# Layer 0 attention rewritten: two heads in the row halves of TensorE, all heads resident, one planned order

**Profile.** The page is one execution under the profiler, slowest core; times in us unless marked ns, Lnnn a source line. Parts: engine busy times, 40 slices in busy tenths (PEclk is TensorE's granted clock), DMA queues, the critical chain, the costliest instruction groups (busy, mean ns, idle before and its releaser), DMA issues. The chain is left out here.

```text
span 449.0 us, 6418 instructions; the slowest of 8 cores (439.8 to 449.0 us)
## 1 busy us (share of the span) xinstructions
PE 398.2 (89%) x2338; PEld 262.2 (58%) x2338; DVE 312.8 (70%) x572; ACT 228.9 (51%) x367; POOL 114.9 (26%) x147
## 2 busy tenths in 40 slices
PE   3398795999999999999989989949999999999987
PEld 3276653564555555544768867735655655564576
DVE  4845493676487387744576676853999999998673
ACT  4135102465555565588445663627646555667512
POOL 4900020000100000000007620313755645667300
PEclk8589786799999999999999999978999999999999
DMA  7027982005702700001019203660536367343010
GB/s 176 28 94 194 240 135 73 0 2 73 145 2 37 108 5 0 4 13 59 1 38 353 82 1 79 151 172 14 131 79 152 78 197 167 84 99 81 24 49 23
DMA packets 23195, 38.67 MB, mean 86 GB/s; under 512 B 3992, under 2 KB 10904, under 8 KB 23036
## 3 DMA queue, kind: packets, MB, share of 16 engines
q1 hardware_dynamic: 23164, 38.27, 35.5%
HBM read 21.08 MB, written 4.92 MB: 58 GB/s over the span
## 5 line engine op out<-in xcount | busy, mean ns | idle before, releaser
L510 DVE TENSOR_REDUCE a_part_max<-psum 128x1 f32<-128x512 f32 (+3 forms) x152 | 92.5, 657 | 47.5 <-PE psum L678 33.5
L633 ACT ACTIVATE a_probs<-psum 128x512 f32<-128x512 f32 (+1 forms) x152 | 82.8, 577 | 55.3 <-PE psum L706 23.0
L674 PE MATMUL psum<-a_k,a_q 128*128 128x512 f32 (+3 forms) x192 | 72.8, 434 | 6.2 <-DMA a_k<-key_scratch 5.5
L706 PE MATMUL psum<-a_q,a_k 128*128 128x512 f32 (+3 forms) x192 | 70.2, 413 | 4.0 <-DMA a_q<-a_max_low 3.9
L1281 ACT ACTIVATE arena<-psum 128x896 f32<-128x896 f32 (+4 forms) x48 | 38.9, 810 | 48.7 <-PE psum L1550 48.1
L1247 POOL TENSOR_TENSOR arena<-arena,keep_sb 128x128 f32<-128x128 f32 x64 | 50.7, 810 | 32.1 <-ACT arena L1303 32.1
L674 PEld LDWEIGHTS psum<-a_k,a_q 128*128 128x128 f32 x192 | 40.4, 215 | 28.5 <-DVE a_part_max L510 19.2
L1371 DVE TENSOR_TENSOR arena<-arena 128x896 f32<-128x896 f32 (+6 forms) x52 | 48.2, 928 | 3.5 <-PE psum L1571 1.2
L706 PEld LDWEIGHTS psum<-a_q,a_k 128*128 128x128 f32 x192 | 37.8, 200 | 16.4 <-ACT a_probs L633 8.9
L1549 PE MATMUL psum<-queries,keys_hh 128*128 128x512 f32 (+4 forms) x96 | 37.0, 390 | 7.8 <-DMA queries<-a_q_low 7.0
L1571 PE MATMUL psum<-arena,a_values 128*64 128x512 f32 (+7 forms) x256 | 41.1, 424 | 1.1 <-POOL arena L1247 1.0
(11 more groups left out here) (197 smaller groups left out, 708.2 us busy)
## 6 DMA issues: line engine op xcount, KB each, us to landing
keys_hh<-a_k_high SPq DMA_DIRECT2D x26, 128.0 KB, 2.4
queries<-a_q_high SPq DMA_DIRECT2D x26, 128.0 KB, 2.4
a_q<-query_scratch SPq DMA_DIRECT2D x24, 128.0 KB
a_k<-key_scratch SPq DMA_DIRECT2D x24, 128.0 KB
a_raw<-w SPq DMA_DIRECT2D x3, 768.0 KB, 4.6
key_scratch<-a_probs SPq DMA_DIRECT2D x8, 256.0 KB, 6.0
arena<-wq SPq DMA_DIRECT2D x1, 2048.0 KB, 12.7
a_wo<-wo SPq DMA_DIRECT2D x8, 256.0 KB, 3.3
```

Source lines behind the costliest of these rows:

```text
L510: nc.vector.reduce_max(part_max[:, h:h + many, qb, s], bank[:, 0:many * width].rearrange("p (h n) -> p h n", h=many), AXIS.X).then_inc(sma ...
L633: nc.scalar.activation(probs[:, kb % 2, h:h + many, q0:q1], score_bank(n, many, q1 - q0), ACT.Exp, scale=HD0 ** -0.5).then_inc(exps_done, 1)
L674: last = nc.tensor.matmul(to, q3[quad % 2][:, h, qb * P:qb * P + P], k3[quad % 2][:, h, 512 * s:512 * s + width], start=True, stop=not dia ...
L706: last = nc.tensor.matmul(to, k3[quad % 2][:, h, kb * P:kb * P + P], q3[quad % 2][:, h, q0:q1], start=True, stop=not diagonal)
```

**Starting point.**

- Time, median of 3 runs: 449.0 us (447.76 to 449.63)
- Profiled execution: 450.76 us, span 449.0 us (slowest core)
- TensorE matmul busy: 398.2 us (89%)
- VectorE busy: 312.8 us (70%)
- ScalarE busy: 228.9 us (51%)
- GpSimd busy: 114.9 us (26%)
- TensorE, 0 to 20 us: 6.30 us busy, granted clock 0.71
- TensorE, 60 to 80 us: 14.29 us busy, granted clock 0.66
- TensorE, 100 to 120 us: 19.61 us busy, granted clock 1.00

**Reference program.**

```python
x = x + attn0(layernorm(x))           # the change acts here
x = x + ternary_ffn(layernorm(x))
x = x + attn1(layernorm(x))           # RoPE, ALiBi, tanh cap, 32 heads, 8 groups
x = x + expert_ffn(layernorm(x))

def attn0(x):                         # H = 16 heads, HD = 16, S = 1024
    q, k, v = x @ wq.T, x @ wk.T, x @ wv.T      # split into heads
    scores = where(causal, q @ k^T / sqrt(HD), -inf)
    out = softmax(scores) @ v
    return out @ wo.T
```

**Change tried.** The function of layer 0 attention is written anew; the layers after it are the same. Heads are paired: one head of a pair lies in rows 0 to 49 and the other in rows 64 to 113 of one tile, and their score matmuls are issued one after the other on 64-row halves, into two banks. The tiles hold all 16 heads. The head parts are moved from SBUF to SBUF by one DMA per head and block row, with no DRAM scratch. Projections are plain fp32 matmuls, with no split of x or of the weights. The work is cut into 8 units (a quad and a half of the query rows), and one function plans, at build time, a common order of projections, maxima, couples of exponentials, mixes and small items that TensorE, VectorE and ScalarE all follow. One reduction takes the maxima of both heads of a pair. Masks are added in two 64-row pieces per head. The ternary signs of the following feed-forward layer are computed on GpSimd in place of VectorE.

```diff
-def layer0_attention(nc, rows, next_rows, x_dram, ident, masks_dram, psum, weight_parts, wq0, wk0, wv0, wo0, wo_sb, ternary, scales):
...
+def merge(units, maxes, couples, groups, group_of, projections):
...
+    PE_COLUMN, MIX_COLUMN, COLUMN, PASS = 0.46, 2.0, 1.04, 100.0
+    HOP, MAX_LAG = 200.0, 4000.0
...
+    tail = [("scale", 0), ("pair", 0), ("pair", 1), ("scale", 1), ("scale", 2), ("pair", 2), ("pair", 3)]
...
+    while True:
+        choices = []
+        if next_project < projections:
+            start = max(pe, evacuated[next_project - 4] if next_project >= 4 else 0.0)
+            choices.append((start, 3, "project", None))
+        at = slot_free[items % 2]
+        now = max(pe, at)
+        u, i = next_max
+        pending = [(max(now, neg_at[t]), 0, ("turn", t)) for t in turns] + [(max(now, out_at[o]), 1, ("out", o)) for o in outs]
+        if u <= last_unit:
+            pending.append((max(now, loaded(u)), 2, ("max", u, i)))
+        elif not turns:
+            pending += [(max(now, ready_tail(entry)), 3, entry) for entry in tail if ready_tail(entry) is not None][:1]
+        if pending:
+            start, _, entry = min(pending, key=lambda p: (p[0], p[1]))
+            choices.append((start, 2, "item", entry))
+        if to_project:
+            choices.append((max(pe, to_project[0][1]), 0, "pair", to_project[0][0]))
+        if next_couple < len(couples) and next_project == projections:
+            cu, kb, pair, per, q0 = couples[next_couple]
+            g = group_of[cu, kb]
+            if cu in max_at and g - 4 < next_mix:
+                freed = exp_end[2 * next_couple - 2] if next_couple else evacuated[-1]
+                choices.append((max(pe, freed, max_at[cu]), 1, "couple", next_couple))
+        if next_mix < len(groups) and next_couple > groups[next_mix][3]:
+            gu, kb, q0, last = groups[next_mix]
+            start = max(pe, exp_end[2 * last + 1] + HOP)
+            if kb == 0 and gu > 0:
+                start = max(start, out_at[gu - 1])
+            behind = group_of[couples[min(next_couple, len(couples) - 1)][:2]] - next_mix
+            choices.append((start, 0 if behind >= 3 else 4, "mix", next_mix))
+        if not choices:
+            return order
+        start, _, kind, what = min(choices, key=lambda c: (c[0], c[1]))
+        if kind == "project":
+            order.append(("project", next_project))
+            pe = start + 1720.0
+            act = max(act, pe + HOP) + 600.0
+            evacuated.append(act + 900.0)
...
+            name, n = what[0], items % 2
+            if name == "max":
+                qb, s, width, pair, per = maxes[units[u][1]][i]
+                pe = start + scores_cost(per, width, s == units[u][1])
+                dve = max(dve, pe + HOP) + 2 * per * width * COLUMN + 120.0
+                next_max = [u, i + 1]
+                if i + 1 == len(maxes[units[u][1]]):
+                    dve += 200.0
+                    neg_at[u] = dve + HOP
+                    turns.append(u)
+                    next_max = [u + 1, 0]
...
+            elif name == "turn":
+                pe = start + 150.0
+                dve = max(dve, pe + HOP) + 700.0
+                max_at[what[1]] = dve + MAX_LAG
+                turns.remove(what[1])
+                if what[1] == last_unit:
+                    order.append(("sum", 0))
+                    dve += 1700.0
+                    summed[0] = dve + HOP
+            elif name == "out":
...
+def layer0_attention(nc, rows, next_rows, x_dram, ident, tables_dram, psum, weights_dram, wo0, wo_sb, ternary, scales):
...
+    QUAD, PAIRS, HALVES = 4, H0 // 2, SEQ // 512
+    QUADS = H0 // QUAD
+    UNITS = [(quad, half) for quad in range(QUADS) for half in range(HALVES)]
+    NU = len(UNITS)
+    TILE = P // 2
+    MAX_ROW = 3 * HD0
+    ROWS = MAX_ROW + 2
+    GROUP_SLOTS, RING = 4, 3
...
+        q3 = sb("q3", [P, HALVES, PAIRS, 512], FP32R)
+        k3 = sb("k3", [P, PAIRS, SEQ], FP32R)
+        probs = sb("probs", [P, GROUP_SLOTS, QUAD, 512])
+        values = sb("values", [P, NB, H0, HD0 + 1])
+        kh, kl = sb("kh", [P, KC, SEQ]), sb("kl", [P, KC, SEQ])
+        out_sb = sb("out_sb", [P, 2, 512])
...
-        scratch = [nc.dram_tensor(f"{n}_scratch", [2, SLOTS, P, SEQ], FP32).ap() for n in ("query", "key")]
...
+        PROJECTIONS = [(Q, 0, 0), (K, 0, 0), (V, None, 0), (V, None, 1), (Q, 0, 1), (K, 0, 1), (V, None, 2), (V, None, 3),
+                       (Q, 1, 0), (K, 1, 0), (Q, 1, 1), (K, 1, 1)]
...
+        ORDER = merge(UNITS, MAXES, COUPLES, GROUPS, group_of, NP)
...
+        slot = lambda n: psum[:, 2 * (n % 2):2 * (n % 2) + 2, :]
+        ring_bank = lambda step, n: psum[:, 4 + step % RING, 0:n]
+        OUT = 7
+        proj_bank = lambda n: psum[:, 4 + n % 4, :]
...
+        WARM = 40
...
+            def move(issuer, quad, halves, which, part):
+                for hh in range(QUAD):
+                    head = QUAD * quad + hh
+                    c, at = head // 8, HD0 * (head % 8)
+                    cols = slice(512 * halves[0], 512 * halves[-1] + 512)
+                    src = parts[which][part][at:at + HD0, c, cols].bitcast(FP32)
+                    for block_row in (((0, 2), (1,)), ((0, 1), (2,)))[which][part]:
+                        to = slice(TILE * (hh % 2) + HD0 * block_row, TILE * (hh % 2) + HD0 * block_row + HD0)
+                        pair = 2 * quad + hh // 2
+                        if which == K:
+                            dst = k3[to, pair, cols]
+                        else:
+                            dst, src_q = q3[to, halves[0]:halves[-1] + 1, pair, :], src.rearrange("d (a n) -> d a n", n=512)
+                        issuer.dma_start(dst.bitcast(FP32), src if which == K else src_q)\
+                            .then_inc(moved_of(quad, halves[0]), 16)
...
+                def put_max(u):
+                    quad, half = UNITS[u]
+                    sp.wait_ge(max_copied, 2 * u + 2)
+                    for par in range(2):
+                        for row, part in ((MAX_ROW, max_high), (MAX_ROW + 1, max_low)):
+                            at = TILE * par + row
+                            sp.dma_start(q3[at:at + 1, half, 2 * quad:2 * quad + 2, :].rearrange("o h n -> o (h n)").bitcast(FP32),
+                                         part[8 * par:8 * par + 8, :].bitcast(FP32)).then_inc(max_rows, 16)
...
+                move_parts(sp, 0, (0,), Q)
+                for which in (Q, K):
+                    move_parts(sp, 0, (1,), which)
...
+                move_parts(sp, 1, (0, 1), Q)
+                move_parts(sp, 1, (0, 1), K)
+                put_max(1)
+                move_parts(sp, 2, (0, 1), Q)
+                move_parts(sp, 2, (0, 1), K)
+                put_max(2)
+                move_parts(sp, 3, (0, 1), Q)
+                put_max(3)
...
+                for n, (_, signs) in enumerate(ternary):
+                    pool.wait_ge(scaled, 3 * n + 3)
+                    nc.gpsimd.tensor_scalar(signs, raw[n][:, :], half_scale[:, n:n + 1], None, ALU.is_gt).then_inc(sign_steps, 1)
+                    nc.gpsimd.tensor_scalar(raw[n][:, :], raw[n][:, :], minus_half[:, n:n + 1], None, ALU.is_lt)\
+                        .then_inc(sign_steps, 1)
+                    pool.wait_ge(sign_steps, 2 * n + 2)
+                    nc.gpsimd.tensor_tensor(signs, signs, raw[n][:, :], ALU.subtract).then_inc(signs_done, 1)
...
+                    qb, s, width, pair, per = MAXES[UNITS[u][1]][i]
+                    scores = slot(n)[:, :, 0:per * width].rearrange("p b (h n) -> p b h n", h=per)
+                    nc.vector.reduce_max(part_max[:, u % 2, s, :, pair:pair + per, qb], scores, AXIS.X).then_inc(free, 1)
...
+                def exps(c):
+                    u, kb, pair, per, q0 = COUPLES[c]
+                    g = group_of[u, kb]
+                    if pair == 0 and g >= GROUP_SLOTS:
+                        act.wait_ge(mixes_done, g - GROUP_SLOTS + 1)
+                    to = probs[:, g % GROUP_SLOTS, :, q0:512].rearrange("k (b a) n -> k b a n", a=2)
+                    for par in range(2):
+                        step = 2 * c + par
+                        act.wait_ge(scores_ready, c + 1)
+                        nc.scalar.activation(to[:, pair:pair + per, par, :],
+                                             ring_bank(step, per * (512 - q0)).rearrange("k (b n) -> k b n", b=per), ACT.Exp,
+                                             scale=HD0 ** -0.5).then_inc(exps_done, 1)
+                def copy_out(u):
...
-                        for h in range(h0, h0 + many):
-                            to = bank[:, (h - h0) * width:(h - h0) * width + width]
-                            diagonal = s == qb // 4
-                            last = nc.tensor.matmul(to, q3[quad % 2][:, h, qb * P:qb * P + P],
-                                                    k3[quad % 2][:, h, 512 * s:512 * s + width], start=True,
```

(134 more changed lines are left out.)

792 lines of the change are left out of this document (317 added, 475 removed).

**Estimate beforehand.** TensorE was taken to bound layer 0 attention: about 135 us of work from about 17 us, with about 15 us of waits, ends it at about 168 us. With 217.2 us carried over, that gives 385 us, range 370 to 406.

**After the run.** The kernel now needs 3.4% less time.

| | before | after |
|---|---|---|
| Time, median of 5 runs | 449.52 us (447.76 to 450.53) | 435.8 us (431.14 to 437.13) |
| Ratio after/before | | 0.966 [0.961, 0.971] |
| First exponential, slowest core | 76.43 us | 57.04 us |
| First exponential to last, mean of 8 cores (of cores 0 to 3) | 140.1 us (139.6) | 138.5 us (136.0) |
| Granted clock in that phase, mean of 8 cores (of cores 0 to 3) | 0.98 (0.985) | 0.86 (0.875) |

Some executions run slower on one die of four cores, at a lower granted clock, and the profiled one of the kernel after is one of them (median span 432.7 us on cores 4 to 7, 427.0 us on cores 0 to 3), so cores 0 to 3 are given beside the mean where it matters, and the ratios leave such executions out.

The account below looks back on a forecast made before the run.

Parts of the forecast that it names:

- Scores, masks and small work fall from 105 to 55 us.: TensorE in the quads of layer 0 attention: two heads at once in two row halves cut this work to about 55 us.
- the 93 us forecast: TensorE's work in the exponentials' phase: about 55 us of scores, masks and small work, and about 38 us of four-head mixes.
- About 15 us of waits.: Layer 0 attention: about 15 us of waits, counted on top of TensorE's about 135 us of work.
- The middle in sum.: First to last exponential in layer 0 attention: 93 us of TensorE work and some 18 of waits, 111 us.
- Projections near 20 us: Start of layer 0 attention: full fp32 projections take TensorE near 20 us, starting at about 17 us.
- moves mostly hidden: Many small moves of head parts, 0.57 us an issue, mostly hide behind projections, but the second unit may wait.
- 10 us stood in the sum: Before the first exponentials of layer 0 attention: some 10 us for the first quad's maxima.
- 10 us of transposes and tail.: Layer 0 attention: transposes and the tail at its end take TensorE 10 us.
- The later layers: Everything after layer 0 attention stays the same, its 217.2 us carried over whole.

**Why the prediction was wrong.**

The direction was right, and two heads in two 64-row halves do run at once: with the same matmuls one after the other over all 128 rows the new kernel took 475.3 us, with halves 435.8 us, so without them it would have lost to the old one (449.5 us). The size was wrong by 51 us (385 forecast, 435.8 measured), all of it inside layer 0 attention, which was to end at 168 us and ended at 219.5 us on the slowest core.

**Main cause of the outcome.** What the kernel gained is its start: the first exponential came at 57.0 us in place of 76.4 us on the slowest core, and the tail gave 8 of these 19 us back. The phase of the exponentials, where most of the gain was forecast, gave almost nothing. The change took about 28 us of full-speed work off TensorE there (busy time times granted clock: 138 us before, 110 us after), but from the first exponential to the last it still took 140.0 us on the slowest core, after 140.8 us, since TensorE's granted clock in it fell from 0.97 to 0.85 and 10 us of idle time appeared. On this core the clock stood at 0.50 (1.2 GHz) in several stretches in which TensorE was busy 5.00 of 5.00 us. The prediction carried the old clock over; its sum has no term for it.

Two things made the clock low, and the runs show both. First, waits: TensorE was busy 0.04 of the 4 us before the first fall and 1.88 of the 4 us before a later one. Filling the 4.7 us wait before the first fall only moved that fall by up to 5 us (on one core from 48 to 53 us, behind a stretch with 1.21 of 3.00 us busy), and changed nothing in the time (433.6 us). With that stretch filled too, the clock stayed at 1.00 from 50 to 76 us on seven of eight cores, though the kernel took 443.6 us. The score matmuls on all 128 rows did not escape such a fall either. Second, rows: they decide how soon a full TensorE gets its clock back. The serial order on 48 to 64 rows had 0.51 with TensorE busy 252.9 of 256.7 us and took 548.4 us; on 128 rows it had 0.94, was back at full clock after 18 us, and took 475.3 us. With 48 or 50 rows a half padded by zero rows to 64, the clock from 92 to 190 us was 1.00 on all 8 cores, and the phase was 7 us shorter (131.6 against 138.5, mean of the cores; 4 us on cores 0 to 3 alone). The clock's share on the slowest core is at most 20 us (129.94 us busy x 0.15); padding brought back 4 to 7 of them, and that part is shown. The rest was not brought back by any run that did not pay for it elsewhere.

Step by step, on the slowest core:

- **"Scores, masks and small work fall from 105 to 55 us."** The mechanism held, the size did not: the forecast halved the whole term, as if a pair cost what one matmul had and as if masks and small work halved too. On average at full clock one matmul of 512 columns freed TensorE after 0.31 us before (0.22 to 0.44 us; the 0.24 us that the forecast read was a low one), and a pair after 0.38 us, against 0.59 us for two one after the other on 128 rows. The 73,728 pair columns of the kernel are 144 pairs of 512, so by an estimate the pairs cost 144 x (0.38 - 0.31) = 10 us more than half. The masks were not halved at all: the four pieces of a pair take 0.11 us, and its two masks took about 2 x 0.05 us before (0.04 us each in the maxima, 0.06 us in the exponentials). For 128 such groups that is an estimated 128 x (0.11 - 0.05) = 8 us more than half. Together this is about the 17 us by which TensorE's work in the phase, 110 us, exceeds the 93 us forecast. The Trainium skill, "TensorE: Matmul & The Clock Gate", Part 3, "Measured speedup vs the span model", gives 3.07x for four row tiles of 32 rows. These traces have 0.59 / 0.38 = about 1.5x for two of 64 rows: less than the number of tiles, as there.
- **"About 15 us of waits."** TensorE was idle 10 us of the 140, so the amount was fair. The place was not: the maxima of the second unit were complete late, and ScalarE stood still for 7.7 us before 78.67 us. With filling that held the clock at 1.00 up to 76 us the phase still took 140.1 us (mean of 8 cores). And the waits cost more than their length, since the clock fell behind them.
- **The middle in sum.** Forecast 93 us of TensorE work and some 18 of waits, 111 us. Measured 110 us of full-speed work, 20 us lost to the clock, 10 us idle: 140, or 29 us over.
- **"Projections near 20 us", "moves mostly hidden".** The projections ran from 17 to 44 us, 27 us. The moves were not hidden: 12 issues take 7.5 us of one queue, TensorE waited 4.67 us for them, and the first exponential came 13 us behind the projections where 10 us stood in the sum. Together 10 us over.
- **"10 us of transposes and tail."** It took 22.5 us. Four normalisations on VectorE took 8.91 us, 2287 ns each, beside the sign operations that the change put on GpSimd. With the signs on VectorE they took 1.38 us and the tail shrank from 21.4 to 13.6 us (mean of 8 cores), though that kernel was no faster (439.2 us), as its phase grew by 5 us. The tail is 12 us over, some 8 of which are this collision. The Trainium skill, "SBUF — State Buffer", "Who interferes with whom", says that `tensor_scalar` on VectorE can take a port pair that it shares with GpSimd, and that the one who comes second is blocked. The two durations, 8.91 and 1.38 us, agree.
- **The later layers** were right: 214.5 us against 217.2 carried over.

7 + 3 + 29 + 12 = 51 us over, where 168 us was the forecast end.

What stays open is how the 30 us between work and length of the middle divide between the clock and the plan's waits, and how the clock's part divides between waits and rows. They overlap: a slow clock makes later waits shorter, and each filling that raised the clock was itself work in TensorE's order, and drove all 128 rows. Padding without the slow clearing, or a plan that completes the second unit's maxima earlier, was not tried.

**What to carry to other kernels.**

When matmuls move to part of the array's rows, price them twice: by what a pair frees TensorE after, and by the granted clock that they will have. Here two matmuls in two halves cost 0.65 of two serial ones (0.38 against 0.59 us), and the clock in that phase fell by an eighth; zero rows up to the edge of the half cost no visible matmul time (0.38 us a pair as before) and gave part of it back. Look also at what TensorE did before each fall of the clock: here the falls lay behind stretches with waits, and matmuls on few rows made the low clock last. A busy share near 100% shows neither, so multiply busy time by granted clock before comparing kernels. Work put on GpSimd "for free" must be checked against what VectorE does at that moment, above all short operations on the path to the next stage.

**What the runs showed of the hardware that was not expected.**

- TensorE with its queue full, 252.9 of 256.7 us busy, ran at a granted clock of 0.51 with matmuls of 48 to 64 rows and at 0.94 with the same order over 128 rows. Both had run their projections on 128 rows at 1.00 just before (40 to 46 us), both fell behind a wait (at 49 and 54 us), and the one on 128 rows was back at 1.00 at 72 us, the other at 288 us.
- 14 to 16 zero rows more per half moved the clock from 92 to 190 us from 0.93-1.00 to 1.00 on all cores. The first low stretch on core 4 took 14 us in place of 24.
- Four bf16 mask matmuls of 64x64 free TensorE after 0.11 us on average when the two halves alternate (0.07 us at best), and after 0.22 us in one half.
- A `tensor_scalar` of 4 elements a partition took 4.70 us while a GpSimd MEMSET ran (0.17 us otherwise). One of 256 elements took 2287 ns beside GpSimd's sign operations and 1.38 / 4 = 0.35 us without.
